# Last layer of an eight-core block: order of the weight sums on VectorE, place of one 2 MB load, and finer store waits

### What is the reference?

```python
def block(x, W, bias, w1, s1, w2, s2, h1, sh1, h2, sh2, w3, s3):   # x: (8, 2048, 1024)
    h = layernorm(x) @ W.T + bias
    x = x + cumsum(h.reshape(-1, 1024), axis=-1).reshape(x.shape)
    y = layernorm(x)
    g = silu((y @ w1.T) * s1) * ((y @ w2.T) * s2)                  # 1024 -> 4096
    g = gelu((g @ h1.T) * sh1)                                     # 4096 -> 4096
    g = gelu((g @ h2.T) * sh2)                                     # 4096 -> 4096
    return x + (g @ w3.T) * s3                                     # 4096 -> 1024
```

### Which lines change?

In w3 units 49 to 51 VectorE forms S1 and S2 of the next group after C12, no longer between the read of product 5 and C11. The load of the second chunk's input is issued in unit 50 behind the last residual load, no longer in unit 48 behind the second one; its four sums, formed in unit 49 before, are spread over unit 51. The four store semaphores become eight, one set for even and one for odd units, so that the second chunk's first unit waits only for the stores that used the buffers it overwrites.

```diff
@@ SyncE, w3 units @@
                         load_residual(0)
                         e.wait_ge(s_pe, PE_AT["P", n - 1, 4])
                         load_residual(1)
-                        if c == 0:
+                    elif j < 3:
+                        for b in range(4):
+                            e.wait_ge(s_out[(j - 1) % 2][b], 16 * (2 * c + 1))
+                        load_residual(j + 1)
+                        if c == 0 and j == 2:
                             e.wait_ge(s_xnst, 16)
                             e.dma_start(out=sl[PLACES[1, "h1"]["X"]][:, :], in_=xnd).then_inc(s_xnld, 16)
-                    elif j < 3:
-                        for b in range(4):
-                            e.wait_ge(s_out[b], 16 * (4 * c + j))
-                        load_residual(j + 1)
...
-                                    ).then_inc(s_out[b], 16)
+                                    ).then_inc(s_out[j % 2][b], 16)
@@ VectorE, first_layer @@
                 if pr == 0 and c:
                     for b in range(4):
-                        e.wait_ge(s_out[b], 64)
+                        e.wait_ge(s_out[0][b], 32)
                 e.tensor_tensor(c22_big, B[:, :], q_big(c), ADD).then_inc(v_c22, 1)
@@ VectorE, outputs (units 49 to 51) @@
                 e.tensor_tensor(q_o, D, s1_o, ADD).then_inc(v_q, 1)
-                if q + 1 < NCH * NQ:
-                    weight_sum(q + 1, 1)
-                    weight_sum(q + 1, 2)
                 e.wait_ge(s_pe, PE_AT["P", n, 2])
...
                 e.scalar_tensor_tensor(x22, B, sb_, x22, MUL, ADD).then_inc(v_c22, 1)
+                if c == 0 and j == 3:
+                    x_sums(1, (3, 2))
                 e.wait_ge(s_pe, PE_AT["P", n, 3])
                 e.wait_ge(v_r12, outs_upto(n))
                 e.scalar_tensor_tensor(x12, D, sa, x12, MUL, ADD).then_inc(v_c12, 1)
+                if q + 1 < NCH * NQ:
+                    weight_sum(q + 1, 1)
+                    weight_sum(q + 1, 2)
+                if c == 0 and j == 3:
+                    x_sums(1, (1,))
                 e.wait_ge(s_pe, PE_AT["P", n, 4])
                 e.wait_ge(v_r21, outs_upto(n))
                 e.scalar_tensor_tensor(x21, B, sb_, x21, MUL, ADD).then_inc(v_c21, 1)
-                if c == 0 and j == 1:
-                    x_sums(1)
+                if c == 0 and j == 3:
+                    x_sums(1, (4,))
@@ ScalarE, first_layer @@
                     e.wait_ge(g_u1, 2 * pairs_upto(n - 1))
+                if c and pr == 0:
+                    e.wait_ge(s_out[1][1], 32)
                 for h in range(2):
```

More of the change, by code:

```diff
@@ L217, in build_nc @@
         s_rx = [[sem("s_rx%d_%d" % (t, i)) for i in range(4)] for t in range(2)]
-        s_out = [sem("s_out%d" % i) for i in range(4)]
+        s_out = [[sem("s_out%d_%d" % (t, i)) for i in range(4)] for t in range(2)]
         s_pe = sem("s_pe")
@@ L479, in _ @@
                             e.wait_ge(s_st22[t2], 16 * 15 * (c + 1))
+                        if c:
+                            for t in range(2):
+                                for b in range(4):
+                                    e.wait_ge(s_out[t][b], 32)
                         load_residual(0)
@@ L495, in _ @@
                         e.dma_start(out=outT[o * P:(o + 1) * P, c * C + h * HT: c * C + (h + 1) * HT], in_=t
-                                    ).then_inc(s_out[b], 16)
-            for b in range(4):
-                e.wait_ge(s_out[b], 16 * 8)
+                                    ).then_inc(s_out[j % 2][b], 16)
+            for t in range(2):
+                for b in range(4):
+                    e.wait_ge(s_out[t][b], 64)
         @block.gpsimd
@@ L803, in weight_sum, with x_sums @@
                     e.tensor_tensor(ssum(4), blk(q, 1), ssum(2), SUB).then_inc(v_S[4], 1)
[L805 to L816, removed]
+            def x_sums(c, ks):
+                for k in ks:
+                    if k == 3:
+                        if c == 0:
+                            e.wait_ge(v_xn, 8)
+                        else:
+                            e.wait_ge(s_xnld, 16)
+                        out, t, u, op = x_sum3(c, 3), x_blk(c, 1, 1), x_blk(c, 0, 1), SUB
+                    elif k == 2:
+                        e.wait_ge(v_X[3], c + 1)
+                        out, t, u, op = x_sum3(c, 2), x_sum3(c, 3), x_blk(c, 0, 0), ADD
+                    elif k == 1:
+                        out, t, u, op = x_blk(c, 0, 1), x_blk(c, 0, 1), x_blk(c, 0, 0), SUB
+                    else:
+                        e.wait_ge(v_X[2], c + 1)
+                        out, t, u, op = x_sum3(c, 4), x_blk(c, 1, 0), x_sum3(c, 2), SUB
+                    e.tensor_tensor(out, t, u, op).then_inc(v_X[k], 1)
             def t3(c, layer, k0, k1):
@@ L1113, in _ @@
             residual(1, 5)
-            x_sums(0)
+            x_sums(0, (3, 2, 1, 4))
             residual(1, 6)
```

### What does the profiler show before the change?

The page is one execution under the profiler, slowest core; times in us unless marked ns, Lnnn a source line. Parts: engine busy times, 40 slices in busy tenths (PEclk is TensorE's granted clock), DMA queues, the critical chain, the costliest instruction groups (busy, mean ns, idle before and its releaser), DMA issues.

```text
span 2328.1 us, 28490 instructions; the slowest of 8 cores (2301.1 to 2328.1 us)
## 1 busy us (share of the span) xinstructions
PE 2252.3 (97%) x10051; PEld 1010.3 (43%) x10256; DVE 1142.1 (49%) x1112; ACT 501.9 (22%) x711; POOL 369.5 (16%) x484
## 2 busy tenths in 40 slices
PE   5999999999999999999989999999999999999999
PEld 2434344444444444444434444444444444444444
DVE  7767896333334533333655679433333533333374
ACT  4445442111111111111102554111111111111100
POOL 0024452001000010000102456000010000100000
PEclk9888999999999999999999999999999999999999
DMA  7734554655658556565996445445454664544584
GB/s 237 151 85 63 105 86 79 110 93 99 105 86 172 92 98 106 87 111 88 193 186 123 78 82 93 88 87 117 82 106 99 145 122 82 110 95 92 110 200 123
DMA packets 87692, 259.94 MB, mean 112 GB/s; under 512 B 10497, under 2 KB 25857, under 8 KB 86274
## 3 DMA queue, kind: packets, MB, share of 16 engines
q0 software_dynamic: 50688, 184.57, 46.2%
q1 hardware_dynamic: 36002, 73.42, 10.8%
q10 hardware_dynamic: 864, 0.10, 0.0%
HBM read 408.00 MB, written 34.60 MB: 190 GB/s over the span
## 4 chain that ended last, share of the span: by engine, by line
PE 85%; DMA 5%; DVE 4%; issue 3%; SPq 1%; ACT 1%; POOL 1%; DVEq 0%; another core or an unknown queue 0%; ACTq 0%; POOLq 0%
PE ps L686 69%; PE ps L644 12%; PE ps L601 2%; DMA sl<-sp 1%; DMA sp<-tmp 1%; DMA sl<-xT 1%; DVE sums L803 1%; DMA tmp<-x1d 1%; DMA raw<-w3w 1%; SPq L415 1%; PE ps L579 1%; PE ps L581 1%; DVE sl L844 0%; DMA outT<-sl 0%; DVE sums L787 0%
## 5 line engine op out<-in xcount | busy, mean ns | idle before, releaser
L686 PE MATMUL ps<-sl,raw 128*128 128x512 bf16 x4515 | 1020.2, 381 | 19.8 <-POOL sl L551 6.5
L686 PE MATMUL ps<-sl,sums 128*128 128x512 bf16 x3387 | 765.9, 379 | 6.4 <-DVE sums L793 2.3
L686 PEld LDWEIGHTS ps<-sl,raw 128*128 128x128 bf16 x4608 | 451.6, 98 | 566.8 <-issue 28.5
L686 PEld LDWEIGHTS ps<-sl,sums 128*128 128x128 bf16 x3456 | 337.5, 98 | 411.5 <-issue 4.4
L644 PE MATMUL ps<-sl,raw 128*128 128x512 bf16 x1004 | 241.2, 391 | 11.0 <-DVE sl L844 5.4
L905 DVE TENSOR_TENSOR tmp<-ps,tmp 128x512 f32<-128x512 f32 x60 | 41.5, 692 | 379.5 <-PE ps L686 360.5
L644 PE MATMUL ps<-sl,sums 128*128 128x512 bf16 x753 | 182.7, 391 | 6.4 <-DVE sums L803 5.4
L507 POOL DMA_DIRECT2D raw<-h2w x128 | 67.5, 530 | 706.6 <-PE ps L686 682.7
L1218 ACT ACTIVATE sl<-ps,sh_sb 128x512 bf16<-128x512 f32 x64 | 44.0, 687 | 591.6 <-PE ps L686 562.4
L507 POOL DMA_DIRECT2D raw<-h1w x128 | 68.2, 535 | 620.7 <-PE ps L686 573.4
L644 PEld LDWEIGHTS ps<-sl,raw 128*128 128x128 bf16 x1024 | 100.7, 100 | 141.5 <-issue 47.4
(11 more groups left out here) (105 smaller groups left out, 1243.4 us busy)
## 6 DMA issues: line engine op xcount, KB each, us to landing
raw<-h1w POOLq DMA_DIRECT2D x128, 512.0 KB, 7.9
raw<-h2w POOLq DMA_DIRECT2D x128, 512.0 KB, 8.5
raw<-w POOLq DMA_DIRECT2D x64, 512.0 KB, 8.1
raw<-w3w POOLq DMA_DIRECT2D x32, 512.0 KB, 11.9
sp<-tmp SPq DMA_DIRECT2D x120, 128.0 KB, 9.5
x1d<-sl SPq DMA_DIRECT2D x16, 512.0 KB, 3.4
sl<-sp SPq DMA_DIRECT2D x8, 1024.0 KB, 8.9
sl<-sp SPq DMA_DIRECT2D x8, 896.0 KB, 11.7
```

Of the source, the lines that this page charges most:

```text
L686: m = e.matmul(one_bank(n, p), lhs(group_of(n), p)[:, k * P:(k + 1) * P], opnd(c, layer_of(i), RHS[p], k), start=(opens and k == 0), stop= ...
```

### What were the times without the change?

| what | value |
|---|---|
| time before, median of 3 runs | 2314.82 us (2314.78 to 2314.84) |
| the profiled execution's own time | 2329.64 us |
| its span, slowest core (core 0) | 2328.1 us |
| spans of the eight cores | 2301.1 to 2328.1 us |
| TensorE busy, share of the span | 2252.3 us, 97% |
| VectorE busy, share of the span | 1142.1 us, 49% |
| longest wait of TensorE for VectorE's C22 in the first chunk's w3 units, cores 0, 1, 4, 5 | 6.0, 5.4, 4.9, 6.2 us |
| weights of w3, 512 KB each, from issue to landing, median and longest | 11.9 and 22.8 us |

### What happened to the run time?

The edit hardly moved the run time (-0.48%).

The kernel takes 2303.4 us (median; 2301.2 to 2304.8 us), against 2314.8 us before. The ratio to the kernel before is 0.9952, with a 95% interval of 0.9934 to 0.997. The profiled execution took 2301.17 us, and its cores span 2291.4 to 2299.6 us, against 2301.1 to 2328.1 us. The execution profiled before was itself 14.8 us over its median, so these spans overstate the gain.

The account below looks back on a forecast made before the run. The prediction took TensorE, busy 97% of the span, as the bound. Removed waits and clock loss summed to 12.1 us on core 0, taken as 11 us for the slowest core, giving 2303.8 us, range 2299.5 to 2309.

Parts of the forecast that it names:

- The wait for C22 and the clock behind it: Unit 49, core 0: TensorE's 6.0 us wait for C22 and about 3.0 us of lowered clock after it both go.
- the sums have time enough behind C12: Units 49 to 51: S1 and S2, moved behind C12, have some 10 us until product 6 of the next unit.
- the 2 MB load leaving would bring back about half of the 2.3 us wait for S2: Unit 49, ahead of product 6, core 0: residual and w3 weights land earlier, gaining 1.1 us.
- The finer store waits: Second chunk's first unit, core 0: the 1.7 us wait for the sum at line 860, behind a store, goes.
- The slower side that was named: Unit 51: 2 MB near the second chunk's weights delays C12 and S1 some 10 us, twice, plus clock drop; 2321 us, chance 0.03.
- what the prediction said to the weights: First chunk: the 2 MB leave the stretch with full DMA engines, so the w3 weights land earlier; no landing time given.
- The sum: Whole kernel: 6.0 + 3.0 + 1.1 + 1.7 + 0.3 = 12.1 us gained on core 0, 11 us on the slowest core.
- the terms for this stretch: Units 48 to 53, core 0: C22 wait 6.0, clock 3.0, S2 wait 1.1, store wait 1.7 us.
- For the second chunk: Second chunk, core 0: only 0.3 us of waiting for C22 there, counted as gained.

### Why was the prediction right, and which of its steps were not?

**Main cause.** In the last units of a chunk (49 to 51) VectorE adds four result blocks, C11, C22, C12 and C21, onto the residual, and TensorE's last product of the unit waits for C22. The kernel became 11 us faster (2314.8 to 2303.4 us, ratio 0.9952, interval 0.9934 to 0.997) because VectorE no longer forms S1 and S2, the weight sums of the next unit, which wait for weights in flight, ahead of C11 to C22. Before, TensorE waited 4.1 to 10.0 us for C22 in unit 49 on the eight cores, after the change on none. With the old order put back alone the kernel took 2311.3 us (ratio 0.9989, 0.9973 to 1.0004); with the 2 MB load put back alone it took 2302.2 us (ratio 0.9941, 0.9919 to 0.9963), so the gain stayed. The intervals of these two runs do not meet.

**The wait for C22 and the clock behind it: right, and the larger part.** The prediction took 6.0 us of waiting and 3.0 us of lower clock for core 0 in unit 49. From VectorE's read of product 6 in unit 49 to that in unit 50 the kernel before took 33.33 us on core 0 and the kernel after 24.17 us: 9.2 us. Over the eight cores the same stretch fell from 30.9 to 37.1 us to 24.2 us. For the other cores the prediction named waits of 4.9 to 6.2 us, read from three of them; all eight show 4.1 to 10.0 us. TensorE's granted clock behind core 0's stall was 0.70 of 2.4 GHz over 9.9 us, so part of the time it ran at its 1.2 GHz level; after the change the stretch behind product 3 (core 7) shows 1.00. The first matmuls behind the stall, core 0 before:

```profile
1190.93 4.85 PE L686 MATMUL ps<-sl,raw 128*128 128x512 bf16 x11 [6.04 <-DVE sl L1009]
```

These took 0.44 us each, where 32 matmuls at full clock take 7.07 us, 0.22 us each. The Trainium skill, page "TensorE: Matmul & The Clock Gate", section "What's actually happening", names the same two levels and says that the lower one is the default and activity lifts it; the trace agrees, with 32 matmuls in 9.9 us behind the stall and 47 without it.

**That the sums have time enough behind C12: right, with less to spare than was taken.** The prediction gave the sums some 10 us behind C12, until product 6 of the next unit. That is where VectorE reads product 6; TensorE needs S2 where product 6 starts. On core 7 after the change C12 started at 1169.04 us, the sums were done at 1172.25 us, and product 6 started at 1175.61 us: 6.6 us in all, 3.4 us to spare. It was enough: even with the 2 MB load in its old place, on the core where a weight block landed 24.5 us after its issue, S1 waited 1.8 us behind C12 and the stretch from unit 49 to 50 took its 24.2 us.

**That the 2 MB load leaving would bring back about half of the 2.3 us wait for S2: wrong.** This wait stands in unit 49 behind sums that are held by the first residual in unit 48. In the kernel before, that residual was issued ahead of the 2 MB, on core 0 from 1138.56 us, the 2 MB at 1144.04 us; and with the load gone from there, VectorE on core 7 still waits for it (last row):

```profile
1138.56 1.97 SPq L468 DMA_DIRECT2D tmp<-x1d  x4
...
1144.04 0.83 SPq L485 DMA_DIRECT2D sl<-xnd  x1
```

```profile
1136.86 0.75 DVE L1047 SCALAR_TENSOR_TENSOR tmp<-ps,s_sb,tmp 128x512 f32<-128x512 f32 x1 [2.36 <-DMA tmp<-x1d]
```

The load has no visible part in the wait for S2: with the load moved, cores 1, 3, 4 and 7 still show 1.7 to 2.3 us, and with the load put back alone cores 1, 2, 3, 4 and 7 show 1.3 to 2.3 us. On the slowest core after the change, core 7, VectorE waited 2.4 us for that residual, TensorE then 2.25 us for S2, and the clock fell to a mean of 0.82 over the next 9.4 us: 4.1 us in all from unit 48 to 49 (21.5 against 17.35 us). This is what is left to gain in this stretch.

**The finer store waits: right in kind, under-sized for three of the eight cores.** The prediction took the 1.7 us that core 0 showed. Before the change the second chunk's first stretch, from its first to its second unit, took 12.5 to 19.0 us by core, after it 12.5 us on all: up to 6.5 us (2.4, 3.4 and 6.5 us on three cores), on core 0 1.6 us and on the others less. With the old waits put back alone it took 13.0 to 18.3 us, the kernel took 2307.7 us, and the ratio rose from 0.9952 to 0.9974 (0.9956 to 0.9992). By time alone this is not settled, as the intervals overlap; by the trace each core waits again for a store. The finer waits alone, with order and load as before, gave 0.9991 (0.9977 to 1.0004), not clear of no change.

**The slower side that was named.** The prediction feared that the 2 MB, issued beside the second chunk's first weights, would hold up unit 51. This collision is real: with the load moved and the old order of the sums, S1 in unit 51 stood 4.1 to 9.6 us on the eight cores, the stretch from unit 51 to 52 took up to 29.2 us in place of 20.7, and the kernel took 2311.3 us; with the load also in its old place that stretch took 20.7 us. With the new order it does not show: after the change S1 of unit 51 has no idle time before it on any core.

**Why the place of the load was worth nothing.** It did what the prediction said to the weights: the longest landing of w3 weights in the first chunk fell from 19.6-24.9 to 15.2-16.4 us by core. GpSimd issues these loads and SyncE the 2 MB; the Trainium skill, page "DMA: Bandwidth & Descriptors", section "Issuing engines are not separate DMA queues", says that transfers of all engines end up on the same 16 DMA engines and interleave, and these landings agree. But once the sums stood behind C12, TensorE waited for no landing of that length.

**The sum.** For core 0 the prediction added 12.1 us and took 11 us for the slowest core; 11.4 us were measured between the medians. Part of this closeness is luck. From unit 48 to unit 53 core 0 gained 14.4 us (113.3 to 98.9 us), where the terms for this stretch made 11.8, core 2 gained 20.3 us (119.3 to 98.9) and core 1 4.8 us (106.1 to 101.3). For the second chunk the prediction took 0.3 us; its units 48 to 51 gained 0.4 to 2.0 us by core. The slowest core is not the same one before and after, and core 0 was the slowest in the profile before for a reason ahead of the change: it ran its first 200 us at a mean granted clock of 0.85 (core 2 at 0.97) and reached unit 48 at 1150.4 us, six of the others at 1128.7 to 1134.7 us.

### What carries over to other kernels?

On an engine that works in program order, place work that waits for a transfer behind all work that another engine needs sooner; a landing that is late then costs nothing as long as it stays within the time left (here 3.4 us on one core, of which 1.8 us were used when the 2 MB load stood in its old place). Here, moving a large load out of a full stretch only moved the collision, as long as the order that made it hurt was still there (2311.3 us, against 2313.8 us with both as before). Where a wait guards a buffer, let it name the stores that read this buffer and no others: a count over all stores adds the landing of the last one.

### What did the hardware show that was not expected?

A wait of 2.25 us was enough to lower TensorE's clock, but not each time. On core 7 after the change, 32 matmuls behind the wait for S2 took 8.75 us; on core 0 before the change the same number took 7.07 us behind a wait of the same length:

```profile
1149.75 8.75 PE L691 MATMUL ps<-sl,sums 128*128 128x512 bf16 x32 [2.25 <-DVE sums L798]
```

```profile
1167.46 7.07 PE L686 MATMUL ps<-sl,sums 128*128 128x512 bf16 x32 [2.25 <-DVE sums L793]
```

The six profiles hold 17 such waits of 2.1 to 2.3 us at this place. Behind nine of them the next 32 matmuls took 7.07 us, behind eight 8.70 to 8.75 us. What decides between the two is not shown.

The delay from unit 48 to 49, where VectorE waits for the first residual, goes by pairs of cores (0 and 1, 2 and 3, and so on). In 23 of the 24 pairs of the six profiles, exactly one core takes clearly more than 17.4 us from unit 48 to 49 (18.1 to 22.3 us), and it is the one that reaches unit 48 later in its own span; in the last pair both do. The Trainium skill, page "HBM Reference", section "Specifications (TRN2)", says that the two cores of a pair share the bandwidth of one memory domain. That would fit, but no run here tests it, and the cause stays open.
